# GNN layer, one core: a second gathered tile per turn by column copies on ScalarE with indices in aligned lines, and all 128 row transfers of the first tile on the sync engine

## The edit

GpSimd gathers one tile less per turn: the last tile of main chunk 9 now comes from a burst. The dense chunk's fourth tile, which that burst gave before, is filled by 128 copies of one column each on ScalarE, from a transposed copy of the table on chip (`table_T`, two halves of the nodes on partitions 0 to 63 and 64 to 127). A per-column scale (`parity`) zeroes the half that isn't wanted, and a matmul with `fold` adds both halves into the dense chunk's PSUM tile. All 128 row transfers of the fifth tile are issued by SP. Both are in nine batches; the ninth comes in chunk 0 of the turn itself. A batch's indices lie in one line of 16 words. Row indices are stored as byte offsets, and row transfers address the table as bytes. The transposed table is made in seven parts in the first stage, and the five loads of `q` for the last stage all come after the last burst.

```diff
-SPARE = 1
-BATCHES = 8
-SP_ROWS = 80
+SPARE, SPARE2 = 1, 9
+SP_ROWS = 128
 ACT_ROWS = P - SP_ROWS
+BATCHES = 9
+LINE = 16
...
             def fetch_rows(b, i, first=False):          # sync engine
-                n = SP_ROWS // BATCHES
+                lo, hi = SP_AT[i]
                 if i == 0:
                     sp.wait_ge(sp_list_landed, 16 * b + 16)
                     if not first:
                         sp.wait_ge(msg_ready, super_chunk(b - 1, TURN) + 1)
                     sp.nop(nofuse=True)
-                for j, row in enumerate(row_values(mybir.EngineType.SP, sp_list, i, n)):
-                    e = i * n + j
-                    sp.dma_start(rows[e:e + 1, SLOTS, FAR], table[bass.ds(row, 1), :]).then_inc(
-                        sp_far_landed[i * SP_PARTS // BATCHES], 16)
+                for j, row in enumerate(registers(mybir.EngineType.SP, sp_list[0:1, i * LINE:i * LINE + hi - lo], LAST_ROW)):
+                    sp.dma_start(slot_row(lo + j), row_at(row)).then_inc(sp_far_landed[i * SP_PARTS // BATCHES], 16)
...
+        def row_at(row):
+            return table_bytes[bass.ds(row, 4 * H)]
+
+        def slot_row(e):
+            return rows[e:e + 1, SLOTS, FAR].bitcast(U8)
...
             def super_round(s, last=False):             # sync engine
...
+                    if d == 0:
+                        fetch_rows(s, BATCHES - 1)
+                    if d == 1 and not last:
+                        load_parity(s + 1)
                     if not last and p > TURN:
                         fetch_rows(s + 1, p - TURN - 1)
...
             def fetch_rows(b, i, first=False):          # ScalarE
...
-                for j, row in enumerate(row_values(mybir.EngineType.Activation, act_list, i, n)):
-                    e = SP_ROWS + i * n + j
-                    nc.scalar.dma_start(rows[e:e + 1, SLOTS, FAR], table[bass.ds(row, 1), :]).then_inc(
-                        act_far_landed[i * ACT_PARTS // BATCHES], 16)
+                found = registers(mybir.EngineType.Activation, act_list[0:1, i * LINE:i * LINE + hi - lo + end - col], LAST_ROW)
+                for j, node in enumerate(found[hi - lo:]):
+                    e = col + j
+                    node = nc.s_assert_within(node, 0, COLS - 1, skip_runtime_bounds_check_because="src names a node")
+                    one = nc.scalar.activation(cols[:, e:e + 1], table_T[:, bass.ds(node, 1)], ACT.Copy,
+                                               scale=parity[:, e:e + 1])
+                one.then_inc(cols_ready, 1)
...
             def super_round(s, last=False):             # GpSimd
                 for d in range(STEPS):
...
+                    elif d == SPARE2 and not last:
+                        gather(super_main(s, d), k, T - 1, part2_landed)
...
-            def dense_edge_part(b, at):                 # TensorE
+            def dense_edge_part(b, at, far=True):
                 pe.wait_ge(edge_landed[SLOTS], 16 * b + (16 * RAW + 16))
...
+                nc.tensor.matmul(ps_edge[at][:, 0:T * H], edge[:, SLOTS, :], w_edge[:], start=True, stop=False,
+                                 skip_group_check=True)
+                pe.wait_ge(cols_ready, BATCHES * b + BATCHES)
+                nc.tensor.matmul(ps_edge[at][:, GAP], cols[:], fold[:], start=False, stop=True,
+                                 skip_group_check=True).then_inc(u_ready, 1)
```

More of the change, by code:

```diff
@@ L49, with portions, gnn_layer @@
 TURN = 2
-SPARE = 1
-BATCHES = 8
-SP_ROWS = 80
+SPARE, SPARE2 = 1, 9
+SP_ROWS = 128
 ACT_ROWS = P - SP_ROWS
-SP_PARTS, ACT_PARTS = 4, 2
+SP_PARTS = 4
+BATCHES = 9
+LINE = 16
+LIST = BATCHES * LINE
+def portions(n):
+    ends = [n * i // BATCHES for i in range(BATCHES + 1)]
+    return [(ends[i], ends[i + 1]) for i in range(BATCHES)]
+SP_AT, COLS_AT = portions(SP_ROWS), portions(P)
+ACT_AT = []
+for first, end in COLS_AT:
+    taken = ACT_AT[-1][1] if ACT_AT else 0
+    ACT_AT.append((taken, min(ACT_ROWS, taken + LINE - (end - first))))
+assert ACT_AT[-1][1] == ACT_ROWS
 LN1_EPS = 1e-5
 LN2_EPS = 1e-6
-def gnn_layer(nc, x, src_t, side_t, side_row, far_row, dst_t, edge_t, side_edge_t, w1, b1, w2_t, b2, w3, b3, ln_scale, ln_bias, out):
+def gnn_layer(nc, x, src_t, side_t, side_row, far_list, far_cols, dst_t, edge_t, side_edge_t, w1, b1, w2_t, b2, w3, b3, ln_scale, ln_bias, out):
     N, H = x.shape
@@ L83, in gnn_layer @@
     FB = NJ // FJ
+    TURNED = 2 * ((N + 2 * P - 1) // (2 * P))
+    LOADS = 7
+    PER = TURNED // LOADS
+    assert PER * LOADS == TURNED and PER % 2 == 0 and PER <= FJ and PER * H <= 2 * BANK and TURNED * P <= PADDED
     Q = max(d for d in range(1, P + 1) if NCH % d == 0)
@@ L187, in gnn_layer @@
         mask = sb("mask", [P, T, G])
-        sp_list = sb("sp_list", [1, SP_ROWS], I32)
-        act_list = sb("act_list", [1, ACT_ROWS], I32)
+        far_in = region[0:S + 1, free + T * P:free + T * P + 2 * LIST].bitcast(I32)
+        far_out = region[0:S + 1, free + T * P + 2 * LIST:free + T * P + 4 * LIST].bitcast(I32)
+        assert free + T * P + 4 * LIST <= 2 * NJ * H
+        parity = sb("parity", [P, P])
+        cols = sb("cols", [P, P])
+        fold = sb("fold", [P, H])
         lane_key = sb("lane_key", [P, A1])
         width = sb("width", [P, 1])
-        big = sb("big", [P, RAW * T * H // 2 + NCH])
+        big = table_T[:, 0:RAW * T * H // 2 + NCH]
+        assert RAW * T * H // 2 + NCH <= COLS - RAW * T * H
         agg_in = sums[:, 0:N].rearrange("k (p j) -> k j p", p=NP)
@@ L197, in gnn_layer @@
         q_blk = h_blk[0:NP, 1, :]
-        y_blk = [raw[0:NP, 0:FJ * H], raw[0:NP, FJ * H:2 * FJ * H], big[0:NP, 0:FJ * H],
-                 h_blk[0:NP].rearrange("p s n -> p (s n)"), region[0:NP, 0:FJ * H]]
+        y_blk = [region[0:NP, i * FJ * H:(i + 1) * FJ * H] for i in range(FB)]
+        assert FB * FJ * H <= LANES
         RAW_PAIRS = [(q, min(2 * H, (T - 2 * q) * H)) for q in range((T + 1) // 2)]
@@ L228, in gnn_layer @@
         pad_zero, pad_stored = sem("pad_zero"), sem("pad_stored")
-        q_back, last_q_back = sem("q_back"), sem("last_q_back")
+        q_back = [sem(f"q_back{i}") for i in range(FB)]
         stage_landed, high_ready, rest_ready, middle_ready, lane_ready = (
@@ L238, in gnn_layer @@
         rows_landed = [sem(f"rows_landed{s}") for s in range(SLOTS)]
[L239 removed]
+        sp_list_landed, act_list_landed = sem("sp_list_landed"), sem("act_list_landed")
+        part_landed, part2_landed, parity_landed = sem("part_landed"), sem("part2_landed"), sem("parity_landed")
+        far_landed, far_step, far_ready, far_stored = sem("far_landed"), sem("far_step"), sem("far_ready"), sem("far_stored")
+        slab_landed, slab_turned, slab_copied = sem("slab_landed"), sem("slab_turned"), sem("slab_copied")
+        cols_ready, fold_ready, gap_zero = sem("cols_ready"), sem("fold_ready"), sem("gap_zero")
         sp_far_landed = [sem(f"sp_far_landed{i}") for i in range(SP_PARTS)]
[L241 removed]
         ranges_landed, out_stored = sem("ranges_landed"), sem("out_stored")
@@ L331, in gnn_layer, with registers, sp_rows_landed @@
         FAR = bass.ds((T - 1) * H, H)
-        def row_values(engine, rows_list, i, n):
+        GAP = bass.ds((T - 2) * H, H)
+        def registers(engine, values, top):
             _, found = nc.values_load_multi_w_load_instructions(
-                rows_list[0:1, i * n:(i + 1) * n], engines=bass.OrderedEngineSet([engine]), min_val=0, max_val=N - 1,
+                values, engines=bass.OrderedEngineSet([engine]), min_val=0, max_val=top,
                 skip_runtime_bounds_check_because="src names a node")
             return found
+        def row_at(row):
+            return table_bytes[bass.ds(row, 4 * H)]
+        def slot_row(e):
+            return rows[e:e + 1, SLOTS, FAR].bitcast(U8)
+        def sp_rows_landed(q):
+            return 16 * sum(hi - lo for i, (lo, hi) in enumerate(SP_AT) if i * SP_PARTS // BATCHES == q)
+        LAST_ROW = (N - 1) * 4 * H
         KEY_PARTS = [(0, (T - 1) * P), ((T - 1) * P, T * P)]
@@ L420, in next_key, with load_q, load_parity @@
                     load_key(b + 1, d == STEPS - 1)
-            def load_q(i, landed):
+            def load_q(i):
                 for lo, hi in parts:
-                    sp.dma_start(y_blk[i][lo:hi, :], q_dram[lo:hi, final_cols(i)]).then_inc(landed, 16)
+                    sp.dma_start(y_blk[i][lo:hi, :], q_dram[lo:hi, final_cols(i)]).then_inc(q_back[i], 16)
             def load_list(b):
-                sp.dma_start(sp_list[:], far_row[bass.ds(b, 1), 0:SP_ROWS]).then_inc(sp_list_landed, 16)
+                sp.dma_start(sp_list[:], lists_dram[bass.ds(b, 1), 0:LIST]).then_inc(sp_list_landed, 16)
+            def load_parity(b, first=False):
+                if not first:
+                    sp.wait_ge(cols_ready, BATCHES * b)
+                for half in range(2):
+                    sp.dma_start(parity[half * H:half * H + H, :],
```

(182 more changed lines are left out.)

51 lines of the change are left out of this document (34 added, 17 removed).

## What the kernel has to compute

```python
h = relu(layernorm(x))                              # 12500 x 64
msg = gelu(concat([h[src], edge_attr]) @ W1 + b1)   # 400000 x 64
msg = msg @ W2 + b2
agg = segment_sum(msg, dst)                         # 12500 x 64
u = concat([h, agg]) @ W3 + b3
out = x + gelu(layernorm(u) * scale + bias) + h
```

## Where the time went without the edit

| what | before |
|---|---|
| time, median of 3 runs (lowest, highest) | 3628.46 us (3628.07, 3629.28) |
| the profiled execution: time, span | 3635.98 us, 3634.2 us |
| TensorE (PE) busy | 3115.4 us, 86% |
| GpSimd (POOL) busy | 2694.1 us, 74% |
| VectorE (DVE) busy | 1737.7 us, 48% |
| ScalarE (ACT) busy | 502.2 us, 14% |
| granted TensorE clock, mean of the span | 0.912 |
| row transfers issued, SP and ACT | 4000 and 2400 |
| indirect gathers by GpSimd | 2770 |

### One profiled run, no edit

One profiled execution on the slowest core, in us unless ns is written; L12 is line 12 of the kernel. 1 busy time (PEld: TensorE's weight loads), 2 busy tenths in 40 slices (PEclk: granted clock), 3 DMA queues, 4 the chain that ended last, 5 costly groups with the idle time before them and its releaser, 6 DMA issues.

```text
span 3634.2 us, 89792 instructions
## 1 busy us (share of the span) xinstructions
PE 3115.4 (86%) x18766; PEld 1825.6 (50%) x18767; DVE 1737.7 (48%) x3706; ACT 502.2 (14%) x1294; POOL 2694.1 (74%) x2845
## 2 busy tenths in 40 slices
PE   3566698989899999998998989898989898989896
PEld 2344454545455555555555545454555555545455
DVE  5533344445454444444545444444444444444455
ACT  3321111111111111111111111111111111111112
POOL 7777777777777777777777777777777777777771
PEclk8655699999999999999999999999999999999995
DMA  7222311111111121212111111111111111211112
GB/s 212 69 62 61 74 41 40 40 41 38 42 38 43 38 43 38 42 39 41 39 41 39 41 39 41 40 41 40 41 40 41 39 41 40 41 40 38 43 37 45
DMA packets 194835, 171.55 MB, mean 47 GB/s; under 512 B 72561, under 2 KB 135489, under 8 KB 194174
## 3 DMA queue, kind: packets, MB, share of 16 engines
q0 software_dynamic: 90960, 95.79, 14.0%
q1 hardware_dynamic: 98693, 72.73, 7.4%
q10 hardware_dynamic: 4902, 0.63, 0.1%
HBM read 152.74 MB, written 16.14 MB: 46 GB/s over the span
## 4 chain that ended last, share of the span: by engine, by line
POOL 61%; issue 23%; PE 8%; DVE 2%; DMA 2%; DVEq 2%; POOLq 1%; ACT 1%; ACTq 0%
POOL rows L556 59%; PE psum L872 4%; POOL raw L545 1%; PE psum L853 1%; DMA rows<-table,idx 1%; PE psum L933 1%; DVEq L1098 1%; DVE hot L1078 0%; DVE region L1143 0%; DVEq L1095 0%; PE psum L821 0%; DMA raw<-in_x,side_all 0%; PE psum L813 0%; POOLq L553 0%; DVE rows L1063 0%
## 5 line engine op out<-in xcount | busy, mean ns | idle before, releaser
L556 POOL DMA_INDIRECT rows<-table,idx x2770 | 2632.4, 950 | 845.2 <-issue 836.9
L872 PE MATMUL psum<-region 128*128 128x448 bf16 x10710 | 2175.3, 360 | 9.9 <-issue 9.9
L872 PEld LDWEIGHTS psum<-region 128*128 128x128 bf16 x10710 | 1058.7, 100 | 1102.4 <-issue 207.9
L853 PE MATMUL psum<-hot,msg 128*65 128x64 f32 x6250 | 528.0, 237 | 359.5 <-DVE hot L1078 357.7
L853 PEld LDWEIGHTS psum<-hot,msg 128*65 128x65 f32 x6250 | 493.3, 150 | 533.4 <-DVE hot L1078 472.2
L1078 DVE TENSOR_TENSOR hot<-dst_all,psum 128x320 f32<-128x320 f32 x625 | 304.7, 487 | 743.6 <-issue 743.6
L667 ACT ACTIVATE msg<-rows 128x320 f32<-128x320 f32 x564 | 265.5, 471 | 2774.4 <-DVE rows L1063 2345.8
L1143 DVE TENSOR_TENSOR region<-region,psum 128x896 bf16<-128x896 int32 x510 | 551.3, 1081 | 5.7 <-issue 0.4
L1063 DVE TENSOR_TENSOR rows<-rows,psum 128x320 f32<-128x320 f32 x514 | 249.0, 484 | 622.4 <-DMA rows<-table,idx 604.6
L813 PE MATMUL psum<-w_edge,edge 81*128 81x320 f32 x1128 | 460.1, 491 | 42.2 <-issue 41.9
L1092 DVE TENSOR_TENSOR sums_all<-sums_all,psum 65x64 f32 x625 | 135.8, 217 | 320.9 <-PE psum L853 312.8
(11 more groups left out here) (142 smaller groups left out, 505.5 us busy)
## 6 DMA issues: line engine op xcount, KB each, us to landing
rows<-table SPq DMA_DIRECT2D x4000, 0.2 KB
rows<-table,idx POOLq DMA_INDIRECT x2770
rows<-table ACTq DMA_DIRECT2D x2400, 0.2 KB
edge<-in_edge_t SPq DMA_DIRECT2D x564, 40.0 KB
region<-key_dram SPq DMA_DIRECT2D x51, 256.0 KB
region<-key_dram SPq DMA_DIRECT2D x51, 64.0 KB, 2.9
region<-table SPq DMA_DIRECT2D x7, 448.0 KB
hT_dram<-hT SPq DMA_DIRECT2D x10, 312.5 KB, 3.4
```

The costliest lines, as they stand in the source:

```text
L556: nc.gpsimd.indirect_dma_start(out=rows[:, k, t * H:(t + 1) * H], out_offset=None, in_=table[0:N, :], in_offset=bass.IndirectOffsetOnAxis( ...
L853: last = nc.tensor.matmul(ps_seg[0:H + 1, 0:W], msg[:, at, t, :], hot[:, t, :], start=(t == 0), stop=(t == T - 1))
L872: last = nc.tensor.matmul(ps_dense[t][:, 0:G * H], lane_hot[half][:, a - lo, :], lanes[:, a, piece, :], start=(a == 0 and piece == 0), sto ...
```

## Expected

The prediction took SP's instruction stream to bound the kernel: 56 + 9 = 65 us, about 66 with landing, so a turn 4.7 us longer, times 50, +235 us, giving 3865 us, range 3560 to 3950.

## Measured

New time over old: 1.0943, so slower.

| what | before | after |
|---|---|---|
| time, median (lowest, highest) | 3628.27 us (3627.57, 3629.28), 4 runs | 3970.77 us (3969.49, 3971.49), 4 runs |
| ratio after to before | | 1.0943, 95% interval 1.0924 to 1.0962 |
| the profiled execution: time, span | 3635.98, 3634.2 us | 3970.32, 3968.5 us |
| indirect gathers by GpSimd | 2770 | 2720 |
| row transfers, SP and ACT | 4000 and 2400 | 6400 and 0 |

The change makes the kernel slower by 342.5 us. A turn takes 7.0 us more, and 50 turns make 350 us. The page of the kernel after: the engines' busy time, then the chain that ended last, by engine and by line.

A forecast was written before the change was run, and what follows sets the result against it.

The forecast's parts named there:

- one gather less per turn: Main stage: GpSimd's gathers, 1.25 us each, set the pace; dropping one from each of 50 turns would give back 62 us.
- The sync engine becomes the limit: Main stage: SP, at work about 56 of 61.3 us per turn, gets more work and sets a turn 4.7 us longer.
- ScalarE's copies: Main stage: the column copies on ScalarE should fit in a turn of about 66 us.
- Byte offsets: SP's row transfers: the fused register operation, 77 ns with its gap, becomes needless; a row falls from 0.415 to 0.34 us.
- The opposite case: SP's rows: the move goes too, a row costs 0.27 us, GpSimd sets the pace, 3566 us; chance of faster 0.38.
- Index loads: SP's loads per turn: eight at about 1.7 us become nine at an estimated 1.3, 1.6 us less; alignment thought the reason.
- 56 + 9 = 65 us: SP's turn: 56 us plus 48 rows (16.2) and two parity loads (0.7), less 6.2 on old rows and 1.6 on index loads.
- the landing: Main stage: all rows of a turn must be issued and land between two dense chunks, making 65 us about 66.
- The two parity loads: SP's turn: two added loads of parity, put at 0.7 us per turn.

## Looking back

### Why the prediction had the direction right and the size too small

The main cause of the slowdown is the sync engine's own stream of instructions. It issues all 128 row transfers of a turn and needs 68.3 us for a turn, where GpSimd needs 60. With 108 transfers a turn and every column copy kept, the kernel took 3566.3 us, with 81 it took 3563.4 us, and with 128 it took 3970.8.

- *GpSimd sets the turn, and one gather less per turn gives back about 62 us if nothing else fills it.* Right. With 81 row transfers a turn the kernel was 65 us faster than before.
- *The sync engine becomes the limit.* Right. It waited 5.4 us per turn before and not at all after, and SP makes 58% of the chain that ended last. The kernel that makes only 9 of the 128 column copies a turn took 3968.6 us, so ScalarE's copies fit in the turn, as predicted.
- *Byte offsets take away the fused register operation that formed each row's address, the move beside it stays, a row costs 0.34 us.* Right in kind, and a little too dear: 0.325 us. With row indices in the list the fused operation came back, a row cost 0.415 us and the kernel took 4539.2 us. The opposite case, in which the move goes too and the time falls to 3566 us, did not happen: the trace has one move per row.
- *Index loads cost 1.1 or 2.3 us by alignment; nine aligned ones take 1.3 us each and save 1.6 us a turn.* Nearly: they took 1.36 us in the median, 1.57 at most, and a turn's loads fell from 13.6 to 12.6 us, so 1.0 us was saved. (Eight at 1.7 and nine at 1.3 would have made it 1.9, not 1.6.) That the alignment is the reason isn't shown: no run moved a load's start alone.
- *"That makes 56 + 9 = 65 us", about 66 with the landing, 3865 us.* This is the step that failed. The turn took 68.3 us, and the time was 3970.8 us, above the range's 3950. The sum priced the added instructions and took it that the rest of SP's loop stays as it is. It doesn't. From the loop's branch to the next instruction it takes 2.4 us with 128 rows and took 0.2 before, and three pauses of 0.36 us stand inside the loop. That is 3.3 us per turn, or 165 us in all. The two parity loads took about 1.5 us with their gaps, not 0.7, which adds 0.8, and the index loads saved 0.6 us less than the sum had. The rows were cheaper: 128 at 0.325 us instead of 80 at 0.415 add 8.4 us, where the sum had 10.0. With these four the sum of 65 comes to 68.1 of the 68.3 us. The extra microsecond for the landing was not called for, since SP never waits for the dense chunk.

That the loop's length makes the jump and the pauses was tested alone. With 108 row transfers a turn the jump took 0.2 us and there were no such pauses. With 108 transfers and 40 semaphore instructions that never wait, as many instructions as with 128, the jump took 2.7 us, the pauses were back and the kernel took 3774.9 us instead of 3566.3. About 7 us of that come from the chip of that run, on which the kernel before took 3635.8 us.

By the trace, SP's turn has 331 instructions with 128 row transfers, 309 with 117, 291 with 108, and 307 in the kernel before. The jump is long at 331 and 309 and short at 291 and 307. A limit of length between 307 and 309 would fit that, and so does where the loop lies. Each kernel pauses for about 0.36 us every 128 instructions as it first runs up to and through the loop, as if its code came in blocks of that size. With 331 instructions the edges of these blocks lie before the 31st, 159th and 287th of the loop, with 309 before the 48th, 176th and 304th, so both loops reach into a fourth block. With 291 they lie before the 64th and 192nd, and the loop of 307 begins at an edge, so both stay within three. That instructions are fetched in the long jump can be seen in the trace: with 128 rows and only 9 column copies a turn, where ScalarE's loop is short, five DMA packets of the kind `instruction`, 8 KB each, come in a turn, the first 0.9 us after SP's branch, another 2.2 us later and one after each pause. No run moved the loop's start alone, so whether the length or the number of blocks decides stays open.

The Trainium skill bears on this in "Runtime: NRT & Kernel Launch", section "Instruction fetch mechanics": most engines hold two blocks of 256 instructions, and a branch taken to one that isn't among them has to fetch its block first. If every second edge of the trace is an edge of such a block (those before the 31st and 287th with 331 instructions, before the 48th and 304th with 309), the long jumps belong to loops that touch three blocks of the Trainium skill and the short ones to loops that touch two, and the trace agrees with that rule. The trace's own spacing, 128 instructions and packets of 8 KB, is half of such a block.

### What to carry to other kernels

An engine that only issues transfers has no busy time in the profile and can still be full: take its timeline over one turn, add up the instructions with their gaps, and hold that sum against the turn before giving it more. Where one instruction stream sets the turn, an address calculation per transfer counts: here byte offsets prepared once saved 0.09 us a row, 568 us in all. A loop that grows by a few instructions can lose more at its jump back and in pauses than the instructions themselves cost (with 117 row transfers a turn instead of 108, eighteen instructions cost 2.9 us a turn, and the jump and the pauses 3.5), so look at the time from the branch to the next instruction, before and after.

### What the runs showed of the hardware that was not expected

- The jump back to the start of SP's loop took 0.2 us in the kernels with 237, 291 and 307 instructions in it, and 2.4 to 2.9 us in each kernel with 309 or more, together with pauses of about 0.36 us every 128 instructions. Nine more row transfers, at 0.325 us each, thus cost about 235 us in 50 turns (242 with the 7 us by which the second run's chip was slower), 4.7 us a turn, though SP had 1.5 us a turn to spare.
- Of eight loads of ten indices, 40 bytes apart in the list, every second one took 2.26 us and the others about 1.14; 14 indices at the start of a line of 16 words take 1.36 us, and 15 take 1.57. Between the two places lie 1.1 us, while four values more cost 0.2.
- ScalarE made 14 copies of one column in 2.70 us, 0.19 us apart, though each is shown with 0.28 us: they overlap.
